# A layered kernel's late slots reordered, and its last scan unit with 13 turned states

### Which function is being tuned?

```python
# Mamba, per direction; b, d, n = sequence, channel (256), state (16)
dA = jnp.exp(dt[..., None] * A)
dBu = (dt * xc)[..., None] * Bm[:, :, None, :]
def step(h, inp):
    dA_t, dBu_t, C_t = inp
    h = dA_t * h + dBu_t
    return (h, jnp.einsum('bdn,bn->bd', h, C_t))
...
# channel mixing
k = jnp.square(jax.nn.relu(xm @ Fk.T))
kv = k @ Fv.T
x = x + jax.nn.sigmoid(xm @ Fr.T) * kv
...
# router of the second mixture
tokens = _layer_norm(tokens, ln_gamma, ln_beta)
logits = tokens @ gate_weight.T
probs = jax.nn.softmax(logits, axis=-1)
top1 = jnp.argmax(logits, axis=-1)
rank_e = jnp.cumsum(onehot, axis=0) - onehot
keep = rank < CAPACITY
dispatch = dispatch.at[top1, slot].add(tokens * keep[:, None])
```

### What was edited?

In the last scan unit only states 3, 8 and 13 are spread and 13 are turned. In the slots from 10 on, ScalarE applies the layer norm of the next group (L606, `n4`) after the first two relus and not ahead of them; the router's exponentials come at the head of the slot in which the quarter is placed; the shift of a group (`e1`) is computed by VectorE in the slot of its statistics, ahead of choice and placing, not at the head of the next. The logits of the last quarter are made a group at a time, in slots 14 and 15, and the counts of the last two quarters get another bank.

```diff
--- before.py
+++ after.py
@@ -61,9 +61,11 @@
 
 SPREAD = (0, 2, 4, 7, 8, 9, 13, 15)
 
+SPREAD_OF = {UNITS - 1: (3, 8, 13)}
+
 
 def is_turned(s):
-    return s % STATE not in SPREAD and s >= AHEAD
+    return s % STATE not in SPREAD_OF.get(s // STATE, SPREAD) and s >= AHEAD
 
 
 TURNED = [s for s in range(NSTEP) if is_turned(s)]
@@ -267,7 +269,7 @@
             return PS[:, 1 if f == 1 else 2 + q % 2, 0:TQ * EXPERTS].rearrange("p (t e) -> p t e", e=EXPERTS)
 
         def count_bank(f, q):
-            return PS[:, 1 if f == 1 else 4 + q % 2, 0:TQ * EXPERTS].rearrange("p (t e) -> p t e", e=EXPERTS)
+            return PS[:, (1, 1, 0, 0)[q] if f == 1 else 4 + q % 2, 0:TQ * EXPERTS].rearrange("p (t e) -> p t e", e=EXPERTS)
 
         def tiles_in(g):
             return slice(TG * g, TG * g + TG)
@@ -359,14 +361,15 @@
                 last = nc.tensor.transpose(turn_bank(f, g)[:, D * i:D * i + D], tokn[:, TG * g + i, :], ident[:])
             last.then_inc(sem(f"e{f}_turned"), 1)
 
-        def pe_logits(pe, f, q):
+        def pe_logits(pe, f, q, pairs=(0, 1)):
             if f == 0 and q >= 2:
                 pe.wait_ge(sem("e0_sub"), q - 1)
             if f == 1:
                 pe.wait_ge(sem("b_min"), GROUPS)
                 if q >= 1:
-                    pe.wait_ge(sem("e1_index"), q)
-            for g in (2 * q, 2 * q + 1):
+                    pe.wait_ge(sem("e1_index"), min(q, 2))
+                    pe.wait_ge(sem("e1_sub"), q)
+            for g in [2 * q + k for k in pairs]:
 
                 pe.wait_ge(sem(f"e{f}_tokT"), g + 1)
                 for i in range(TG):
@@ -382,6 +385,9 @@
                 pe.wait_ge(sem("e0_index"), q - 1)
             if f == 1:
                 pe.wait_ge(sem("e1_sub"), q + 1)
+                if q >= 2:
+                    pe.wait_ge(sem("t4_out"), GROUPS)
+                    pe.wait_ge(sem("e1_index"), q)
             earlier = count_bank(f, q)
             mm(earlier, tri[:, 0, :], onehot[:, tiles_of(q), :], start=True, stop=False)
             for j in range(TQ * q + TQ - 1):
@@ -675,7 +681,7 @@
                         last = nc.tensor.transpose(X[s % 2][:, h, P * i:P * i + P],
                                                    uT[:, j % U_RING, i, P * h:P * h + P], ident[:])
             else:
-                if n == 0:
+                if n == min(SPREAD_OF.get(u, SPREAD)):
                     pe.wait_ge(sem("m_split"), u + 1)
                 last = nc.tensor.matmul(X[s % 2][:, 0, :], sel[:, n, :], parts[:, u % 2, :], start=True, stop=True)
             last.then_inc(sem("m_b"), 1)
@@ -1144,16 +1150,18 @@
                     if g >= 2:
                         act.wait_ge(sem("b_x3"), g - 1)
                     nc.scalar.activation(sg[g % 2], PS[:, 3, :], ACT.Tanh, scale=0.5).then_inc(sem("b_gate"), 1)
+                if i >= PLACE and (i - PLACE) % 2 == 0:
+                    act_probs(act, 1, (i - PLACE) // 2)
                 if i >= TAIL:
                     if in_slot(i, TOKENS):
                         act_apply(act, "e1", x, i - TOKENS, 1)
-                    if in_slot(i, APPLY4):
-                        act_apply(act, "n4", r, i - APPLY4, 0)
                 if in_slot(i, HIDDEN):
                     g = i - HIDDEN
                     if g >= 2:
                         act.wait_ge(sem("b_fv"), g - 1)
                     for j in range(FT):
+                        if j == 2 and i >= TAIL and in_slot(i, APPLY4):
+                            act_apply(act, "n4", r, i - APPLY4, 0)
                         act.wait_ge(sem("b_fk"), FT * g + j + 1)
                         nc.scalar.activation(k2[:, g % 2, j, :], PS[:, 5 + j % 2, :], ACT.Relu).then_inc(
                             sem("b_relu"), 1)
@@ -1194,8 +1202,6 @@
                     nc.scalar.activation(rS[g % 2], rS[g % 2], ACT.Identity, bias=1.0).then_inc(sem("b_th1"), 1)
                 if in_slot(i, TOKENS):
                     act_tokens(act, 1, i - TOKENS)
-                if i >= LOGITS and (i - LOGITS) % 2 == 0:
-                    act_probs(act, 1, (i - LOGITS) // 2)
             act_experts(act, 1)
 
 
@@ -1316,7 +1322,12 @@
                     pe_counts(pe, 1, (i - PLACE) // 2)
                 if in_slot(i, HIDDEN):
                     value(i)
-                if i >= LOGITS and (i - LOGITS) % 2 == 0:
+
+                if i == LOGITS + 2 * QUARTERS - 3:
+                    pe_logits(pe, 1, QUARTERS - 1, (0,))
+                elif i == LOGITS + 2 * QUARTERS - 2:
+                    pe_logits(pe, 1, QUARTERS - 1, (1,))
+                elif i >= LOGITS and (i - LOGITS) % 2 == 0:
                     pe_logits(pe, 1, (i - LOGITS) // 2)
             pe_experts(pe, 1)
 
@@ -1370,7 +1381,7 @@
                     s = STATE * u + k
                     dve.wait_ge(sem("m_b"), s + 1)
                     if not is_turned(s):
-                        if k == 0:
+                        if k == min(SPREAD_OF.get(u, SPREAD)):
                             dve.wait_ge(sem("m_du"), u + 1)
 
                         spread = X[s % 2][:, 0:1, :].broadcast_to([P, HALVES, UT])
@@ -1482,7 +1493,7 @@
                         nc.vector.memset(v[:, :, 0:1], 0.0)
                 if in_slot(i, APPLY3):
                     dve_shift(dve, "n3", i - APPLY3, 1)
-                if in_slot(i, TOKENS):
+                if in_slot(i, TOKENS) and i <= TAIL:
                     dve_shift(dve, "e1", i - TOKENS, 1)
                 if in_slot(i, MIX3):
                     dve_mix(dve, link, "b", i - MIX3, axm[i % 2], mix[:, 0:1], mix[:, 1:2])
@@ -1516,6 +1527,8 @@
                     dve_mix(dve, link, "c", g, fxm[g % 3], mix[:, 2:3], mix[:, 3:4])
                 if in_slot(i, OUT3):
                     statistics([("n4", r, i - OUT3, (0,))])
+                if in_slot(i, ADD) and i >= TAIL:
+                    dve_shift(dve, "e1", i - ADD, 1)
                 if i >= LOGITS and (i - LOGITS) % 2 == 0:
                     choose((i - LOGITS) // 2)
                 if i >= PLACE and (i - PLACE) % 2 == 0:
```

### What does the profiler show before the change?

One profiled execution on the slowest core, in us unless ns is written; L12 is line 12 of the kernel. 1 busy time (PEld: TensorE's weight loads), 2 busy tenths in 40 slices (PEclk: granted clock), 3 DMA queues, 4 the chain that ended last, 5 costly groups with the idle time before them and its releaser, 6 DMA issues.

```text
span 1230.7 us, 17148 instructions
## 1 busy us (share of the span) xinstructions
PE 953.8 (78%) x5961; PEld 723.4 (59%) x5961; DVE 1021.2 (83%) x1350; ACT 895.1 (73%) x1620; POOL 947.6 (77%) x541
## 2 busy tenths in 40 slices
PE   5789999999999999999999977735264568887281
PEld 2366776776776776766766766635264235666281
DVE  6499999999999999999999999989233899874241
ACT  2699999999999999999999997632032566564130
POOL 3299999999999999999999998874754354345543
PEclk9799999999999999999999989875577679999586
DMA  5224424325333223323323333431113000000115
GB/s 160 70 70 139 122 87 134 116 94 131 111 96 101 90 84 98 93 82 103 87 88 96 88 91 89 137 123 47 53 59 92 1 0 1 1 9 27 35 55 151
DMA packets 76565, 101.91 MB, mean 83 GB/s; under 512 B 7256, under 2 KB 40920, under 8 KB 76096
## 3 DMA queue, kind: packets, MB, share of 16 engines
q1 hardware_dynamic: 73408, 94.46, 26.0%
q0 software_dynamic: 3072, 6.36, 1.5%
HBM read 85.49 MB, written 15.30 MB: 82 GB/s over the span
## 4 chain that ended last, share of the span: by engine, by line
DVE 36%; issue 23%; PE 22%; POOL 8%; ACT 7%; DMA 2%; POOLq 0%; DVEq 0%; SPq 0%; ACTq 0%
DVE r L1383 17%; DVE PS L1377 7%; PE PS L675 3%; PE PS L696 3%; PE PS L732 3%; POOL dispatched L442 2%; PE PS L432 2%; ACT work L874 2%; PE PS L421 2%; POOL wi L1027 2%; ACT wo L858 2%; DVE work L1475 2%; PE PS L771 1%; ACT rows_out L606 1%; PE PS L373 1%
## 5 line engine op out<-in xcount | busy, mean ns | idle before, releaser
L1027 POOL TENSOR_TENSOR wi<-r,work 128x1024 f32<-128x1024 f32 x256 | 600.6, 2363 | 49.8 <-DVE r L1383 49.7
L1383 DVE TENSOR_TENSOR_SCAN r<-wo,PS 128x1024 f32<-128x1024 f32 x256 | 573.3, 2276 | 6.1 <-PE PS L675 1.5
L696 PEld LDWEIGHTS PS<-ident,wi 128*128 128x128 f32 x2048 | 234.2, 141 | 84.6 <-issue 65.8
L696 PE MATMUL PS<-ident,wi 128*128 128x128 f32 x2048 | 270.2, 275 | 4.4 <-POOL wi L1027 2.7
L874 ACT ACTIVATE work<-work,bT 128x256 f32<-128x256 f32 x508 | 215.3, 496 | 0.2
L858 ACT ACTIVATE wo<-work,acols 128x510 f32<-128x510 f32 x256 | 169.2, 712 | 8.0 <-DVE r L1383 5.6
L858 ACT ACTIVATE wo<-x,acols 128x510 f32<-128x510 f32 x256 | 167.6, 710 | 1.6 <-DVE x L1362 1.3
L675 PE MATMUL PS<-ident,work 128*128 128x128 f32 x1016 | 139.0, 281 | 37.4 <-DVE r L1383 36.7
L675 PEld LDWEIGHTS PS<-ident,work 128*128 128x128 f32 x1016 | 114.1, 143 | 55.1 <-DVE r L1383 54.5
L732 PE MATMUL PS<-xT,w_misc 128*128 128x512 f32 x256 | 125.7, 608 | 1.9 <-ACT xT L649 1.7
L1377 DVE TENSOR_TENSOR PS<-x,PS 128x1024 f32<-128x1024 f32 x65 | 78.8, 1212 | 12.5 <-PE PS L680 11.7
(11 more groups left out here) (190 smaller groups left out, 1733.5 us busy)
## 6 DMA issues: line engine op xcount, KB each, us to landing
work<-c_rows SPq DMA_DIRECT2D x256, 256.0 KB, 3.2
x<-x_in SPq DMA_DIRECT2D x8, 512.0 KB, 5.9
combined<-slots SPq DMA_DIRECT2D x4, 1024.0 KB, 6.1
r<-combined SPq DMA_DIRECT2D x8, 512.0 KB, 6.2
dispatched<-slots SPq DMA_DIRECT2D x2, 1040.0 KB, 7.2
work<-dispatched SPq DMA_DIRECT2D x8, 260.0 KB, 3.7
wi<-wi_in SPq DMA_DIRECT2D x1, 2048.0 KB, 8.1
wo<-wo_in SPq DMA_DIRECT2D x1, 2048.0 KB, 12.5
```

The costliest lines, as they stand in the source:

```text
L696: last = nc.tensor.matmul(y4[:, i, h, :], hC[:, s % RING, UT * h + P * i:UT * h + P * i + P], ident[:], start=(n == 0 and i % 2 == 0 and h ...
L1027: nc.gpsimd.tensor_tensor(halves_of(hC[:, s % RING]), halves_of(hs[:, s % RING]), Cs[:, s % C_RING, :].rearrange("p (h t) -> p h t", h=1). ...
L1383: nc.vector.tensor_tensor_scan(hs[:, s % RING, way], dA[:, s % RING, way], flat(X[s % 2])[:, way], 0.0, ALU.mult, ALU.add).then_inc(sem("m ...
```

### How fast was the old version?

| | |
|---|---|
| time, median of 3 runs | 1234.08 us (1233.2 to 1235.08) |
| the profiled execution's own time | 1232.7 us, span 1230.7 us |
| VectorE (DVE) busy | 1021.2 us, 83% |
| TensorE (PE) matmuls busy | 953.8 us, 78% |
| GpSimd (POOL) busy | 947.6 us, 77% |
| ScalarE (ACT) busy | 895.1 us, 73% |
| scan, L1383 DVE | 256 of 2276 ns |
| multiply by C, L1027 POOL | 256 of 2363 ns |
| multiply of a spread state, L1377 DVE | 129 of 1212 ns |
| scaling of a turned state, L874 ACT | 508 of 424 ns busy (four to a state) |
| chain of waits | DVE 36%, issue 23%, PE 22%, POOL 8%, ACT 7% |

### Faster or slower?

Run time stayed within half a per cent, down by 0.49%.

| | before | after |
|---|---|---|
| time, median | 1234.08 us | 1227.84 us |
| lowest to highest | 1231.95 to 1235.08 (5 runs) | 1226.16 to 1229.98 (5 runs) |
| ratio | | 0.9951, 95% interval 0.9935 to 0.9967 |
| span of the profiled execution | 1230.7 us | 1225.0 us |
| VectorE busy | 1021.2 us | 1022.2 us |

What follows compares the result with a forecast made beforehand. Two stretches on the way to the end, the last scan unit (bound by VectorE) and the late slots, were to add 4.5 and 3.6 us: 8.1 us less, 1226.0 us, with a range of 1221.5 to 1230.5.

Steps and rivals of the forecast that it cites:

- 4.5 us in the last scan unit: Last scan unit through the output projection: five fewer VectorE multiplies, less added waiting, put at a gain of 4.5 us.
- 3.6 us in the late slots: Slots 10 to 12, 14 and 15 and the last sends: together claimed to give 3.6 us.
- VectorE bound the last scan unit, and five multiplies of 1.21 us less would show at its last scan: Last scan unit: VectorE is the bound, and five states no longer spread take 6.0 us off it.
- one for a longer wait: TensorE's burst for the output projection, already costing 1.55 us of waiting, should cost about one more.
- The ten microseconds of statistics behind the last scan stay ten: After its last scan VectorE has ten microseconds of statistics, 804.30 to 814.45, before taking up TensorE's result.
- GpSimd's last product comes only about 3 us earlier, and that is just enough: Last scan unit: nearly full GpSimd ends its last product only about 3 us earlier, just enough given VectorE's statistics.
- Slots 10 to 12 are worth 2.4 us: Slots 10 to 12: 1.3 us in slot 10, of which 0.8 us survives slot 11; slot 12 adds 1.6.
- The last sends gain 1.2 us: Last quarter's sends, behind GpSimd's eight of the third: gain at most 1.69 us idle less 0.3, say 1.2.
- The earlier shift: Slots 14 and 15: the earlier shift takes 2.1 of the 2.76 us off ScalarE's wait.
- the reordered relus: Slots 10 to 12: the second apply, 1.63 us, no longer stands before the relus TensorE waits 3.30 us for.

### Why was the prediction right in its total and where it failed?

The prediction was 8.1 us, from 4.5 us in the last scan unit and 3.6 us in the late slots. Measured were 6.2 us (1234.08 to 1227.84 us, ratio 0.9951, interval 0.9935 to 0.9967). **The main cause of the gain is VectorE's relief in the last scan unit: in the profiled pair its last scan ended 7.2 us earlier, and 3.7 us of that arrived at the output projection. The rest came from GpSimd's last sends, 1.4 us, and 0.85 us from the first experts, which the change doesn't touch.** By that stretch's length the scan unit is worth 3.8 to 4.0 us in all five traces that have it and the same code behind it. What the late slots (from slot 9's reciprocal to the last send) are worth depends on the trace that they are set against: 1.3 us against the profiled kernel before, 4.4 against a second trace of the old slots. The times don't rank the two halves: alone, the scan unit took 3.6 us off by the medians (its interval reaches from 4.1 us less to 1.2 more) and the slots 3.9 (7.3 to 1.6 less).

That the total came within 1.9 us of the forecast is in part luck. In the scan stretch 2.5 us more than forecast and 3.5 us of unforeseen loss nearly cancelled, 0.85 us came from code outside the change, and in the profiled pair the slots gave 1.3 us and not 3.6.

- *VectorE bound the last scan unit, and five multiplies of 1.21 us less would show at its last scan.* Right, and too small: the forecast left 6.0 us less one for a longer wait, and the unit took 7.5 us less, most of it the 6.0 us of the multiplies and 1.2 us of the wait for TensorE behind its burst for the output projection. That wait, which I had expected to grow by one, fell from 1.55 to 0.36 us. Why it fell stays open; it was 0.36 us in all six traces with the new unit, and 1.55 and 0.77 in the two with the old.
- *The ten microseconds of statistics behind the last scan stay ten.* This step failed. They took 13.6 us. VectorE now reached them while GpSimd was still busy with the scan's last products, and small operations of 0.17 us were held until GpSimd's running instruction ended, up to 2.40 us each. With the six small operations moved behind all the statistics, and nothing else, the way from the last scan to the projection took 16.4 us and not 18.8, and the kernel 1222.6 us. My term of 4.5 us for this stretch came out at 3.7. It had no term for this loss, and half a microsecond of the way from 5.0 to 4.5 had no reason given.
- *GpSimd's last product comes only about 3 us earlier, and that is just enough.* Right: it ended 3.64 us earlier and was not the limit, as moving the small operations won 2.4 us with GpSimd's end all but unmoved.
- *Slots 10 to 12 are worth 2.4 us: 1.3 us in slot 10, of which GpSimd's sends leave 0.8 us in slot 11, and 1.6 us in slot 12.* This is the step that missed most in the profiled pair: the lead at the first send of slot 12 was what it had been ahead of slot 10. In slot 10 I had followed ScalarE and TensorE, but VectorE ended the slot, and the relus' earlier end let GpSimd's square of the first two relus start 0.25 us ahead of a VectorE operation, which then took 2.73 us and not 1.28. Holding the square back until that operation was done made the late slots 1.0 us shorter. In slot 11 the square stood behind four sends; I had named that limit, but not its second price: TensorE idled for 2.34 us, its clock fell to half, and the value matmuls and logits took 9.3 us and not 7.7. Putting the square ahead of the sends made the late slots 4.1 us shorter (95.5 us and not 99.6) and the kernel 1221.7 us. Slot 12 gained 1.9 us, the one that came near its forecast.
- *The last sends gain 1.2 us, the idle time of 1.69 us less a gap of 0.3.* Right: the idle time went to 0.30 us and the lead grew by 1.36 us. The earlier shift had taken 1.5 us off ScalarE's wait (from 2.76 to 1.23 us) and not 2.1, which changed nothing, as the sends were the limit.
- *What the reordered relus are worth depends on the clock.* The forecast priced only ScalarE's time. With ScalarE's second apply (the layer norm of the next group) put back ahead of the relus, and the rest as in the changed kernel, the late slots took 101.9 us and not 99.6, and the hidden matmuls 3.2 to 3.6 us and not 1.98; with the old slots and the new scan unit they took 104.1 us, while the profiled execution of the kernel before took 101.0. Of these three, the trace of before is the one against which the new slots gain least. How much of the measured 6.2 us is due to this can't be settled with medians that scatter by several microseconds: the slots alone measured 3.9 us less, in an interval from 1.6 to 7.3 us.

The Trainium skill, "SBUF — State Buffer", section "SBUF: two separate sides", says that VectorE and GpSimd share one pair of ports under an exclusive lock, so that the engine that comes second waits for a whole instruction; its section "Who interferes with whom" exempts operations of VectorE with at most one operand in SBUF outside the faster modes. The traces agree with both: 1.28 us became 2.73 beside a GpSimd instruction of 1.90, while the batch-norm statistics and the operations with an operand in PSUM kept their time. The small operations read one operand in SBUF and were held as well, so by this rule they would be in a faster mode, which no trace shows. In one point the measurement goes further: an operation of VectorE begun at 803.54 stayed until 807.64, through the ends of two GpSimd instructions, not one.

### What carries over to other kernels?

When an engine is relieved, look at what it does next and at what the others do at that moment: work that comes earlier meets other neighbours, and here half of 7.2 us went into a few tiny VectorE operations beside GpSimd's long ones. Put tiny operations of that kind together and where GpSimd is idle, and let a GpSimd instruction that nobody waits for yet start behind VectorE's and not just ahead. On an engine with a fixed order, put the instruction that TensorE waits for ahead of the sends: here the idle TensorE paid twice, 2.34 us of waiting and 1.6 us at the half clock behind it.

### What did the runs show of the hardware?

- A VectorE operation on 8 elements a lane took 0.16 us alone and 1.84, 2.40, 2.35 and 4.22 us beside GpSimd's products and additions. The batch-norm statistics beside the same products kept their time (1.62 to 1.65 us for eight), and so did the operations that read one operand from PSUM (0.68 us).
- TensorE's granted clock fell to half behind idle times of 2.34 to 3.30 us in these slots, not every time: behind 3.30 us four hidden matmuls took 3.02, 3.46, 3.47 and 3.51 us in some places and 1.98 in one, with the same code; behind 2.67 us they took 1.98. Behind the 2.34 us ahead of the value matmuls it fell in all four traces that have this idle time (9.3 to 9.4 us to the choice and not 7.7), and behind idle times of 1.1 to 1.8 us the hidden matmuls took 1.98 or 1.99 every time. The Trainium skill, "TensorE: Matmul & The Clock Gate", section "What's actually happening", has the clock gated to half by recent activity at points that vary from run to run; the spread of 3.1 us between two executions of the same slots agrees.
- From the last send of a mixture to its experts' first result, in code that no kernel here changed, the traces show 15.2 to 16.8 us.
